# An FFN tile's down product moved behind the second column chunk of gate and up

## The chip, the cores and the metric

One core of a Trainium2 chip runs the whole kernel. The time is device microseconds (us) of one execution. The kernel before was timed three times: 2070.71, 2070.73 and 2072.05 us, median 2070.73 us.

## What is computed

```python
h = _layernorm(x) * (1 + ca) + sa
x = x + ga * attn(h)                 # projections q, kv, a and a scan over the sequence
h = _layernorm(x) * (1 + cb) + sb
gate = fp4_linear(h, w_gate)         # h: 2 x 4096 x 512, w_gate and w_up: 1408 x 512
up   = fp4_linear(h, w_up)
hid  = silu(gate) * up
x = x + gb * fp4_linear(hid, w_down) # w_down: 512 x 1408
```

`fp4_linear` first quantises both operands blockwise (16 values share a scale) to a grid of eight magnitudes and their signs. The change lies in the second half, from `gate` to the last line.

## The kernel before

The first half, "mix", runs over groups of 512 rows and ends near 650 us of the profile. The second half, the FFN, runs over 64 tiles of 128 rows, numbered 0 to 63 over both batches. Each engine has a program of its own with a function `tile` (loops of two tiles a pass, with tiles written out singly at both ends of each batch), and semaphores are all that ties the engines together. Nothing reorders an engine's program: the order of the lines in each `tile` is the order of the work.

What each engine does in its own `tile(i)`, with the lines of the profile:

- **PE** (TensorE). `gate_up(i, n)` for the three column chunks n = 0, 1, 2 of 512, 512 and 384 columns: 12 matmuls for gate and 12 for up (L880), since both operands are kept as a high and a low half and three of the four products are taken. `down(i-2)` is the down product of two tiles back, 33 matmuls of 512 columns (L901). Chunk 0 waits for `xT_loaded`, the turned input of the tile; `down` waits for `hT_loaded`, the turned hidden values. The last matmul of each product raises `gate_ready`, `up_ready` or `down_ready`.
- **ACT** (ScalarE). `x_hi(i+1)` (L701) and `h_hi(i-1)` (L716) make the high halves, then come the silu of the gate chunks (L709) and steps of the quantisation and of the normalisation.
- **DVE** (VectorE). At the start `x_lo(i+1)` (L1173), the low half of the next tile's quantised input, and `h_lo(i-1)` (L1239); then `hidden(i,1)` and `hidden(i,2)` (L1180), silu(gate) times up; then the quantisation of tile i's hidden values from `h_max` (L1186) to `h_quantised` (L1234), with that of the input of tile i+2 in between; at the very end `gate_out(i-1)` (L1246), which takes the down product of tile i-1 out of its PSUM bank, scales it and raises `gated_ready`.
- **POOL** (GpSimd). Small factors, the last step of the input's quantisation (L576), the modulation of a later input (L565, L567) and `ffn_add_x` (L596), which adds the residual to what `gate_out` left.
- **SP** (the queue of all transfers). `turn_x(i+1)` (L417) turns the two halves of the next input by a DMA transpose once `x_lo_ready` is up; then a load, `turn_h(i-1)` (L425) once `h_lo_ready` is up, the store of tile i-2 (L434) and the load of a residual (L430).

So a tile's DVE program runs about one tile behind PE's: when DVE reaches `gate_out(i-2)`, at the end of its own tile i-1, PE is in the middle of its tile i. Directly behind `gate_out(i-2)` in DVE's program stands `x_lo(i+1)`.

The two lines that join the engines around the change are DVE's and SP's:

```python
dve.wait_ge(down_ready, i + 1)     # in gate_out(i), L1246
sp.wait_ge(x_lo_ready, i + 1)      # in turn_x(i), L417
```

Of the kernel before, what the change touches and what calls it, by code (L numbers as in the profile page):

```python
# [57 lines left out]
def adaln_block_kernel(nc, x, w_qkva, gamma, w_gate, w_up, w_down, c, w_mod, out):  # L58
# [23 lines left out]
    with ExitStack() as ctx:  # L82
# [44 lines left out]
        def wait(eng, s, value):  # L127

            if not (isinstance(value, int) and value <= 0):
                eng.wait_ge(s, value)  # L130
# [195 lines left out]
        with nc.Block() as block:  # L326
# [455 lines left out]
            def _(pe):  # L782
# [63 lines left out]
                def turn_mix(i, p, js):  # L846
                    for j in js:
                        if j == 0:
                            pe.wait_ge(mix_ready, CH * (i + 1))
                        wait(pe, x1_ready, NJ * i + j - 1)  # L850
                        for m in range(CH):
                            last = pe.transpose(t_bank[j % 2][:, m * P:(m + 1) * P], mixT[p][:, m, j * P:(j + 1) * P],  # L852
                                                ident[:, :])
                        last.then_inc(mix_turned, 1)
# [19 lines left out]
                def ffn_product(i, p, n, part, dst, ready):  # L874
                    at, w = CHUNKS[n]
                    cut = slice(part * F + at, part * F + at + w)
                    m = 0
                    for k in range(KD):
                        for half, wt in ((0, wgu_hi), (0, wgu_lo), (1, wgu_hi)):
                            last = pe.matmul(dst[n][:, 0:w], xT[p][:, half, k, :], wt[:, k, cut],  # L880
                                             start=(m == 0), stop=(m == 3 * KD - 1))
                            m += 1
                    last.then_inc(ready, 1)

                def gate_up(i, p, n):

                    if n == 0:
                        wait(pe, xT_loaded[p], 8 * (i - p) + 16)
                    wait(pe, hidden_ready, NC * (i - 1) + n + 1)
                    ffn_product(i, p, n, 0, g_bank, gate_ready)  # L890
                    ffn_product(i, p, n, 1, up_bank, up_ready)

                def down(i, p):
                    if isinstance(i, int) and i == 0:
                        pe.wait_ge(x1_ready, NJ * NGA)
                    wait(pe, hT_loaded[p], 8 * (i - p) + 16)
                    wait(pe, gated_ready, i - 1)
                    m = 0
                    for k in range(KF):
                        for half, wt in ((0, wd_hi), (0, wd_lo), (1, wd_hi)):  # L900
                            last = pe.matmul(d_bank[p][:, :], hT[p][:, half, k, :], wt[:, k, :],  # L901
                                             start=(m == 0), stop=(m == 3 * KF - 1))
                            m += 1
                    last.then_inc(down_ready, 1)
# [6 lines left out]
                def tile(i, p, b, first, last, b2, b3):  # L911
                    gate_up(i, p, 0)
                    if isinstance(i, int) and i == 0:
                        turn_mix(NGA - 1, 1, (0, 1))
                    if not (isinstance(i, int) and i < 2):
                        down(i - 2, p)
                    gate_up(i, p, 1)
                    if isinstance(i, int) and i == 0:
                        turn_mix(NGA - 1, 1, (2, 3))
                    gate_up(i, p, 2)  # L920

                tiles(pe, tile)
                down(NTA - 2, 0)
                down(NTA - 1, 1)
# [455 lines left out]
```

## Time and profile before

| | |
|---|---|
| median of the three timed executions | 2070.73 us (2070.71 to 2072.05) |
| profiled execution, first to last instruction | 2073.2 us |
| PE busy | 1963.0 us, 95% |
| DVE busy | 1703.8 us, 82% |
| POOL busy | 1106.1 us, 53% |
| ACT busy | 619.0 us, 30% |
| chain that ended last | PE 44%, issue 15%, DVE 15%, DMA 9%, POOL 7%, SPq 7% |

The profiled execution is one execution under the profiler; its span is 2.5 us above the median of the timed ones. Its page gives no other time for it. Matmuls are pipelined and their ends are modelled, so the distance between two starts tells more than a duration. "Idle" time of an engine is listed with what released it; an engine that is busy 95% may still be held up in every tile by something short.

### The profile page before, as it was taken

Reading aid. Unit: us, or ns where it says so; the run is one execution under the profiler, and the core shown is the slowest. Engines: PE = TensorE matmul, PEld = TensorE weight load, DVE = VectorE, ACT = ScalarE, POOL = GpSimd, SP = SyncE. Lnnn points to the kernel's source line nnn. Section 1 sums busy time; section 2 is a strip of 40 time slices with the busy share of each in tenths; the row PEclk is TensorE's granted clock in tenths of the full one; section 3 lists DMA queues with packets and bytes.
Section 4 is the critical chain, followed back from the end, with each engine's and each line's share of the span. In section 5 each row is a group of like instructions: output and inputs, shape, how many; then the busy total and the mean of one; then the engine's idle time right before and its main releaser. Section 6 shows DMA issues by size and latency. Waiting matters only on the chain.

```text
span 2073.2 us, 27562 instructions
## 1 busy us (share of the span) xinstructions
PE 1963.0 (95%) x9401; PEld 930.4 (45%) x9401; DVE 1703.8 (82%) x2223; ACT 619.0 (30%) x878; POOL 1106.1 (53%) x1083
## 2 busy tenths in 40 slices
PE   4879999998999899999999999999999999999996
PEld 3334444444444444444444444444444444444442
DVE  3767776876866889889899898998988989989884
ACT  2224333333321232232322322223222232232321
POOL 2246464645532565665655656556565565565641
PEclk7989999999999999999999999999999999999998
DMA  7845646465552234343343333433434334333242
GB/s 253 279 105 148 167 143 169 141 154 144 150 133 87 64 75 97 68 89 82 70 100 68 81 89 68 98 75 78 94 68 91 80 70 100 68 85 86 68 93 48
DMA packets 417863, 219.20 MB, mean 106 GB/s; under 512 B 356214, under 2 KB 356226, under 8 KB 417804
## 3 DMA queue, kind: packets, MB, share of 16 engines
q1 hardware_dynamic: 417804, 218.44, 42.4%
q8 instruction: 34, 0.56, 0.1%
q14 instruction: 25, 0.20, 0.0%
HBM read 96.48 MB, written 33.57 MB: 63 GB/s over the span
## 4 chain that ended last, share of the span: by engine, by line
PE 44%; issue 15%; DVE 15%; DMA 9%; POOL 7%; SPq 7%; ACT 2%; DVEq 0%; ACTq 0%; POOLq 0%
PE bank L880 22%; PE bank L901 11%; PE bank L827 8%; DMA arena<-arena 6%; SPq L353 3%; SPq L410 3%; DVE arena L1213 2%; POOL arena L558 2%; POOL arena L576 2%; DVE arena L1173 1%; PE bank L793 1%; DVE arena L1180 1%; DVE arena L1060 1%; PE bank L852 1%; DVE arena L1135 1%
## 5 line engine op out<-in xcount | busy, mean ns | idle before, releaser
L880 PE MATMUL bank<-wgu_hi,arena 128*128 128x512 f16 (+1 forms) x3072 | 877.7, 362 | 23.6 <-DMA arena<-arena 22.6
L880 PE MATMUL bank<-wgu_lo,arena 128*128 128x512 f16 (+1 forms) x1536 | 556.1, 362 | 0.0
L827 PE MATMUL bank<-arena,wq_hi 128*128 128x512 f16 x1536 | 464.9, 385 | 17.1 <-DMA arena<-arena 8.1
L880 PEld LDWEIGHTS bank<-wgu_hi,arena 128*128 128x128 f16 x3072 | 300.9, 98 | 346.9 <-DVE arena L1180 26.6
L901 PE MATMUL bank<-wd_hi,arena 128*128 128x512 f16 x1408 | 431.3, 381 | 15.3 <-DMA arena<-arena 15.3
L827 PE MATMUL bank<-arena,wq_lo 128*128 128x512 f16 x768 | 295.1, 384 | 0.0
L901 PE MATMUL bank<-wd_lo,arena 128*128 128x512 f16 x704 | 267.9, 380 | 0.0
L584 POOL TENSOR_TENSOR arena<-arena,h_minus 128x1 f32<-128x1 f32 x64 | 97.9, 1529 | 317.4 <-DVE arena L1206 317.4
L827 PEld LDWEIGHTS bank<-arena,wq_hi 128*128 128x128 f16 x1536 | 151.5, 99 | 199.2 <-issue 19.8
L722 ACT ACTIVATE arena<-arena 128x1408 f32<-128x1408 f32 x64 | 88.2, 1378 | 501.3 <-DVE arena L1213 501.3
L901 PEld LDWEIGHTS bank<-wd_hi,arena 128*128 128x128 f16 x1408 | 138.3, 98 | 184.4 <-DMA arena<-arena 16.7
L880 PEld LDWEIGHTS bank<-wgu_lo,arena 128*128 128x128 f16 x1536 | 150.6, 98 | 150.8 <-issue 1.4
L596 POOL TENSOR_TENSOR arena<-arena 128x512 f32<-128x512 f32 x64 | 164.4, 2568 | 34.3 <-DVE arena L1246 34.3
L688 ACT ACTIVATE arena<-arena 128x512 f32<-128x512 f32 x64 | 52.1, 814 | 407.8 <-POOL arena L560 407.8
L554 POOL TENSOR_TENSOR arena<-arena,ln_eps 128x1 f32<-128x1 f32 x64 | 33.8, 528 | 251.3 <-DVE arena L1126 251.3
L1239 DVE TENSOR_TENSOR arena<-arena 128x1408 f16<-128x1408 f32 x64 | 152.7, 2386 | 14.8 <-ACT arena L716 14.8
L1180 DVE SCALAR_TENSOR_TENSOR arena<-bank,small,arena 128x512 f32<-128x512 f32 (+1 forms) x192 | 132.3, 699 | 31.8 <-PE bank L880 31.7
L709 ACT ACTIVATE arena<-bank,small 128x512 f32<-128x512 f32 (+1 forms) x192 | 122.6, 639 | 55.1 <-PE bank L880 55.0
L1173 DVE TENSOR_TENSOR arena<-arena 128x512 f16<-128x512 f32 x64 | 66.1, 1032 | 88.7 <-ACT arena L701 88.7
L827 PEld LDWEIGHTS bank<-arena,wq_lo 128*128 128x128 f16 x768 | 76.1, 99 | 93.6 <-issue 5.3
L1060 DVE TENSOR_TENSOR_SCAN arena<-arena,bank 128x512 f32<-128x512 f32 x64 | 81.0, 1265 | 37.0 <-PE bank L827 23.2
L1186 DVE TENSOR_REDUCE arena<-arena 128x88 f32<-128x1408 f32 x64 | 103.7, 1620 | 4.5
(132 smaller groups left out, 2696.3 us busy)
## 6 DMA issues: line engine op xcount, KB each, us to landing
arena<-in_L_attn_x_dram SPq DMA_DIRECT2D x32, 1024.0 KB, 6.6
arena<-x_scratch SPq DMA_DIRECT2D x128, 256.0 KB, 2.7
x_scratch<-arena SPq DMA_DIRECT2D x16, 1024.0 KB, 4.4
out_dram<-arena SPq DMA_DIRECT2D x64, 256.0 KB, 2.2
arena<-in_L_wmod_dram SPq DMA_DIRECT2D x6, 1024.0 KB, 8.8
arena<-in_L_attn_W_qkva_dram SPq DMA_DIRECT2D x1, 3072.0 KB, 15.0
wgu_hi<-in_L_ffn_w_gate_dram SPq DMA_DIRECT2D x1, 2816.0 KB, 13.9
wgu_lo<-in_L_ffn_w_up_dram SPq DMA_DIRECT2D x1, 2816.0 KB, 10.4
```

What stands on the lines that cost most here:

```text
L584: pool.tensor_tensor(fst[:, p, HK], fst[:, p, TWO_P], h_minus[:, 0:1], ALU.mult).then_inc(hq_factor_ready, 1)
L596: pool.tensor_tensor(gated[p], gated[p], x_res[p], ALU.add).then_inc(x2_ready, 1)
L709: act.activation(h[p][:, at:at + w], g_bank[n][:, 0:w], ACT.Silu, scale=col("gate_scale", B)[:, b:b + 1]).then_inc(silu_gate_ready, 1)
L722: act.activation(y_h, h[p], ACT.Copy, scale=2.0 ** -22).then_inc(hq_y_ready, 1)
L827: last = pe.matmul(dst[m % 2][:, :].rearrange("p (j t) -> p j t", j=NJ), w[:, k, at], uT[p][:, half, :, k, :], start=(n == 0), stop=(n == ...
L880: last = pe.matmul(dst[n][:, 0:w], xT[p][:, half, k, :], wt[:, k, cut], start=(m == 0), stop=(m == 3 * KD - 1))
L901: last = pe.matmul(d_bank[p][:, :], hT[p][:, half, k, :], wt[:, k, :], start=(m == 0), stop=(m == 3 * KF - 1))
L1060: dve.tensor_tensor_scan(state[m], decay[m % 2], kv_bank[m % 2][:, :], 0.0 if first else state[m][:, GT - 1:GT], ALU.mult, ALU.add).then_i ...
L1173: dve.tensor_tensor(x_half[p][:, 1, :], xn[p], x_half[p][:, 0, :], ALU.subtract).then_inc(x_lo_ready, 1)
L1180: dve.scalar_tensor_tensor(h[p][:, at:at + w], up_bank[n][:, 0:w], col("up_scale", B)[:, b:b + 1], h[p][:, at:at + w], ALU.mult, ALU.mult) ...
L1186: dve.tensor_reduce(s_h[p], blocks(h[p]), AX.X, ALU.max, apply_absolute_value=True).then_inc(hq_amax_ready, 1)
L1239: dve.tensor_tensor(h_half[p][:, 1, :], h[p], h_half[p][:, 0, :], ALU.subtract).then_inc(h_lo_ready, 1)
```

## The change

In PE's `tile`, the second chunk of gate and up is moved ahead of the down product. No instruction is added or removed, and no other engine's program changes.

```diff
                     gate_up(i, p, 0)
                     if isinstance(i, int) and i == 0:
                         turn_mix(NGA - 1, 1, (0, 1))
+                    gate_up(i, p, 1)
                     if not (isinstance(i, int) and i < 2):
                         down(i - 2, p)
-                    gate_up(i, p, 1)
                     if isinstance(i, int) and i == 0:
                         turn_mix(NGA - 1, 1, (2, 3))
                     gate_up(i, p, 2)
```

PE's instructions of one tile before, from the first matmul of chunk 0 to the first of the next tile (L880 is gate and up, L901 down; each product is shown by its first row, and chunk 0 and the down product by two more of their alternating rows):

```order
L880 MATMUL bank<-wgu_hi,arena 128x512 [waits hidden_ready,xT_loaded1]
L880 MATMUL bank<-wgu_lo,arena 128x512
L880 MATMUL bank<-wgu_hi,arena 128x512 x2
...
L901 MATMUL bank<-wd_hi,arena 128x512 [waits gated_ready,hT_loaded1]
L901 MATMUL bank<-wd_lo,arena 128x512
L901 MATMUL bank<-wd_hi,arena 128x512 x2
...
L880 MATMUL bank<-wgu_hi,arena 128x512 [waits hidden_ready]
...
L880 MATMUL bank<-wgu_hi,arena 128x384 [waits hidden_ready]
...
L880 MATMUL bank<-wgu_hi,arena 128x512 [waits hidden_ready,xT_loaded0]
```

The same tile now:

```order
L880 MATMUL bank<-wgu_hi,arena 128x512 [waits hidden_ready,xT_loaded1]
...
L880 MATMUL bank<-wgu_hi,arena 128x512 [waits hidden_ready]
...
L901 MATMUL bank<-wd_hi,arena 128x512 [waits gated_ready,hT_loaded1]
L901 MATMUL bank<-wd_lo,arena 128x512
L901 MATMUL bank<-wd_hi,arena 128x512 x2
...
L880 MATMUL bank<-wgu_hi,arena 128x384 [waits hidden_ready]
...
L880 MATMUL bank<-wgu_hi,arena 128x512 [waits hidden_ready,xT_loaded0]
```

The 33 matmuls of the down product stand 24 matmuls later in their tile, and the second chunk 33 earlier; the waits that each carries go with it.

DVE's program at the place that waits for the down product, the end of one `tile` and the start of the next, is the same before and now:

```order
L1229 SCALAR_TENSOR_TENSOR arena<-arena 128x1408 [waits hq_sum_ready]
L1234 TENSOR_TENSOR arena<-arena 128x1408 [waits hq_minus_scale_ready,hq_grid_ready]
L1246 SCALAR_TENSOR_TENSOR arena<-bank,arena,gb 128x512 [waits out_stored1,down_scale_ready,down_ready]
L1173 TENSOR_TENSOR arena<-arena 128x512 [waits x_hi_ready]
L1239 TENSOR_TENSOR arena<-arena 128x1408 [waits h_hi_ready]
L1180 SCALAR_TENSOR_TENSOR arena<-bank,small,arena 128x512 [waits up_ready,silu_gate_ready]
L1180 SCALAR_TENSOR_TENSOR arena<-bank,small,arena 128x384 [waits up_ready,silu_gate_ready]
L1186 TENSOR_REDUCE arena<-arena 128x88 [waits hq_minus_scale_ready,hidden_ready]
```

Nothing moved here; L1246 (`gate_out`) waits for `down_ready`, and L1173 (`x_lo`) stands right behind it.

## Rows read from the trace of the kernel before

**Rows 1.** The page, sections 1 and 2: busy time, and granted PE clock by slice.
```profile
PE 1963.0 (95%) x9401; PEld 930.4 (45%) x9401; DVE 1703.8 (82%) x2223; ACT 619.0 (30%) x878; POOL 1106.1 (53%) x1083
...
PEclk7989999999999999999999999999999999999998
```

**Rows 2.** Waits, 740 to 2040 us: us in total, times, longest.
```profile
DVE arena L1173 <- ACT arena L701: 83.7, 58, 1.5
...
PE bank L880 <- DMA arena<-arena: 12.3, 26, 0.5
```

**Rows 3.** The chain that ended last: start us, us, what.
```profile
689.28 6.64 PE bank L880 x24
...
777.69 5.35 PE bank L880 x24
...
1929.23 5.35 PE bank L880 x24
...
1986.13 14.26 PE bank L880 x72
2000.39 7.12 PE bank L901 x33
...
2028.89 9.09 PE bank L880 x48
...
2038.08 0.63 DVE arena L1180
```

**Rows 4.** DVE's timeline: start us, us, instruction [idle before <-releaser].
```profile
1338.30 1.08 DVE L1173 TENSOR_TENSOR arena<-arena 128x512 f16<-128x512 f32 x1 [1.41 <-ACT arena L701]
...
1343.22 1.62 DVE L1186 TENSOR_REDUCE arena<-arena 128x88 f32<-128x1408 f32 x1
...
1357.58 0.75 DVE L1246 SCALAR_TENSOR_TENSOR arena<-bank,arena,gb 128x512 f32<-128x512 f32 x1
1359.73 1.08 DVE L1173 TENSOR_TENSOR arena<-arena 128x512 f16<-128x512 f32 x1 [1.41 <-ACT arena L701]
...
2010.75 0.75 DVE L1246 SCALAR_TENSOR_TENSOR arena<-bank,arena,gb 128x512 f32<-128x512 f32 x1
2011.41 0.68 DVE L1173 TENSOR_TENSOR arena<-arena 128x512 f16<-128x512 f32 x1
...
2030.27 2.23 DVE L1239 TENSOR_TENSOR arena<-arena 128x1408 f16<-128x1408 f32 x1 [0.59 <-ACT arena L716]
...
2049.59 0.74 DVE L1246 SCALAR_TENSOR_TENSOR arena<-bank,arena,gb 128x512 f32<-128x512 f32 x1
```

**Rows 5.** PE's timeline, two starts that waited for a turned operand.
```profile
1304.66 0.39 PE L901 MATMUL bank<-wd_hi,arena 128*128 128x512 f16 x1 [0.51 <-DMA arena<-arena]
...
1342.70 0.39 PE L880 MATMUL bank<-wgu_hi,arena 128*128 128x512 f16 x1 [0.28 <-DMA arena<-arena]
1342.92 0.38 PE L880 MATMUL bank<-wgu_lo,arena 128*128 128x512 f16 x1
```

**Rows 6.** SP's timeline, the two transposes that those starts waited for.
```profile
1298.28 4.37 SPq L425 DMA_TRANSPOSE arena<-arena  x1
...
1339.60 1.25 SPq L417 DMA_TRANSPOSE arena<-arena  x1
```

**Rows 7.** All instructions of line 1173: ns min/median/max, first and last start us.
```profile
L1173 DVE TENSOR_TENSOR arena<-arena x64: 680/1081/1094, 645.9 to 2011.4; 128x512 f16<-128x512 f32 x64
```

**Rows 8.** POOL's timeline beside two of the L1173 in rows 4.
```profile
1360.34 1.60 POOL L567 TENSOR_TENSOR arena<-arena,sbb 128x512 f32<-128x512 f32 x1
...
2011.57 1.65 POOL L596 TENSOR_TENSOR arena<-arena 128x512 f32<-128x512 f32 x1 [3.88 <-DVE arena L1246]
```

**Rows 9.** Windows in mix: us, busy us of PE, PEld, DVE, ACT, POOL, then granted clock.
```profile
517.10:518.50 1.40, 0.00 (x0) 0.00 (x0) 1.36 (x4) 1.40 (x5) 1.32 (x2) 1.00 0.00 0
518.50:530.00 11.50, 11.41 (x56) 5.59 (x57) 11.43 (x12) 6.41 (x13) 7.87 (x8) 1.00 0.31 97
405.05:407.00 1.95, 0.00 (x0) 0.00 (x0) 1.92 (x4) 1.95 (x6) 1.78 (x2) 1.00 0.00 0
407.00:414.00 7.00, 6.94 (x28) 3.25 (x29) 6.65 (x9) 3.74 (x9) 5.51 (x7) 0.76 0.26 101
```

## The prediction

> **What bounds the kernel now.** I read the page first: PE is busy 95% of the span at a granted clock of 0.9 or more of full speed in nearly every slice [rows 1], so in the FFN half I look for what keeps PE from being busy all the time. The chain that ended last gives PE's own time for one tile: 72 gate and up matmuls in 14.26 us and 33 down matmuls in 7.12 us, 21.38 us without any wait [rows 3]. The same chain has two tile starts 53 tiles apart, 777.69 and 1929.23 us: 21.73 us a tile. So a tile waits 0.35 us on average. The waits name it: PE's first gate matmul waits for a DMA, 26 times, 0.5 us at most [rows 2], and that DMA is the transpose of the tile's input.
>
> One such start can be followed backwards. PE starts chunk 0 at 1342.70 [rows 5]; the transpose was issued at 1339.60 [rows 6], 3.10 us earlier; the x_lo before it started at 1338.30 and took 1.08 us [rows 4], 0.22 us before the issue. So **PE's tile starts 4.40 us after DVE starts x_lo**. And x_lo started then because its own input, ACT's x_hi, was late: DVE had been idle 1.41 us [rows 4], and that wait occurs in nearly all tiles, 83.7 us in 58 times [rows 2]. The instruction ahead of x_lo in DVE's program, gate_out, did not wait for anything. This is the point that decides.
>
> **The change, step by step.** Let T be the start of PE's tile i. The instructions are the same, so PE's 21.38 us stay. What moves:
>
> 1. *The second chunk comes 33 matmuls earlier.* Its reader, hidden(i,1), gets its product 7.1 us sooner, but it stands behind x_lo and h_lo on DVE, which end only near T + 22. Gain: nothing. The bank it writes is free: the previous tile's hidden(i-1,1) is over near T, and the chunk starts at T + 5.2.
> 2. *The third chunk* ends where it ended, at the tile's end, so hidden(i,2) is not touched.
> 3. *The down product comes 24 matmuls later.* Its input hT has 5.2 us more time. Of the waits for it one is seen in the rows: issued at 1298.28, PE released at 1304.66, 0.51 us idle [rows 5, 6]. Such a wait in few tiles is removed, but no gain follows if the next step sets the pace.
> 4. *gate_out gets its product later.* Spacing of the matmuls is 7.12 / 33 = 0.2158 us. Before, the down product ended near T + 12.5; now 24 + 24 + 33 = 81 matmuls have to pass: 17.48 us, plus 0.17 us because the last one lasts 0.39 us and not 0.22 [rows 5]: T + 17.65. From the modelled end of a product to the start of the DVE instruction that waited for it takes 0.10 us: 2028.89 + 9.09 = 2037.98 against 2038.08 [rows 3]. So gate_out can start at **T + 17.75**. Before, in the tile with T = 1342.70, it started at 1357.58, T + 14.88 [rows 4]. It is now 2.9 us late.
> 5. *x_lo stands right behind it.* Before it started at 1359.73, T + 17.03, after its 1.41 us of idle time [rows 4]; that idle time covers half of the delay, no more. From gate_out's start to x_lo's, with nothing to wait for, is 0.66 us (2010.75 to 2011.41 [rows 4]): x_lo starts at T + 18.41.
> 6. *How long x_lo takes* is the open price. It took 0.68 to 1.09 us, median 1.08 [rows 7]. In the two tiles in rows 4 the long one ran beside POOL's L567, and the short one had a POOL instruction start only after it [rows 8]. In the new order POOL's L567 should end about 18.7 us after h_max (1360.34 + 1.60 against 1343.22), or some 0.3 us sooner because x_lo no longer interrupts it, and h_max starts about 0.5 us after T: near T + 18.9. So x_lo still meets its last part. I take 1.00 us, nearest to the rows with company, and keep 0.68 and 1.09 as ends.
> 7. *The rest of the ring* is as above: 0.22 us to the issue, 3.10 us until PE starts. The next tile can start at T + 17.65 + 0.10 + 0.66 + 1.00 + 0.22 + 3.10 = **T + 22.73**.
>
> PE itself would be ready at T + 21.38, so this ring, down product to gate_out to x_lo to transpose to the next tile's chunk 0, sets the pace: 22.73 in place of 21.73 us, 1.00 us a tile. Nothing else on the ring is later: x_hi was ready 16.5 us after h_max, that is T + 17.0, 1.4 us ahead of x_lo. DVE loses 2.9 us a tile at gate_out, but PE has lost less, since part was idle before. SP has nothing queued in front of the transpose that waits longer: the store of a tile follows POOL's add, which follows gate_out, and is due behind the next turn_h.
>
> It counts for each tile start that follows a down product, tiles 3 to 63: 61 x 1.00 = 61 us. At the end, h_lo(62) stood at 2030.27 [rows 4]; PE's last tile started at 2037.98 - 21.55 = 2016.43, so it stood at T + 13.8. Now it follows gate_out(61), at T + 18.4. With 2.23 us for itself, 0.2 us to the issue and 6.38 us for hT [rows 5, 6] the down product of tile 62 starts near T + 27.2 and ends near T + 34.5, or 1.3 us later on a fallen clock (6.64 against 5.35 us for 24 matmuls [rows 3]); before, gate_out(62) ran at 2049.59, T + 33.2 [rows 4]. The tail grows by 1.4 to 2.7 us; I take 2, with 0 and 8 as ends. **Sum: 61 + 2 = 63 us.** The profiled execution, 2073.2 us, is 2.5 us above the median of the timed ones; against its own span the forecast is 2136, against the median of 2070.73 it is **2134 us**.
>
> Ends for the unknown terms: 0.68 for x_lo and no time from PE's end to DVE give 22.31 a tile, 61 x 0.58 = 35 us, and no growth at the tail: 2106. With 1.09 and a transpose 0.13 us slower 22.95: 61 x 1.22 + 8 = 82 us, 2153.
>
> The Trainium skill, *TensorE: Matmul & The Clock Gate*, section "Back-to-back issue gap", states about 131 ns per matmul of 512 columns as the sustained pace of such a stream. By it the 81 matmuls would be over in an estimated 10.6 us, before gate_out is due, and the move would cost nothing; the trace has 216 ns for every pair of starts in the chain, so the measured pace decides.
>
> **The rivals.**
>
> *A cheaper ring (chance 0.13).* POOL's adds are over when x_lo comes, and it takes 0.68 us in all tiles. The ring is 22.41 us: 61 x 0.68 + 2 = 43 us, 2114 us. For it: POOL waits less while DVE idles at gate_out. Against: the overlap worked out in step 6.
>
> *The clock falls in every tile (0.03).* PE now stands still for about 1.2 us before each chunk 0 (22.73 - 21.55). If the granted clock fell there, each tile would start with slow matmuls on the ring: 1.29 us for the 24 of tile 2 [rows 3], 61 x 1.29 = 79 us on top, 2213 us. Against: in mix a stretch of 1.40 us without a matmul was followed by a clock of 1.00, and one of 1.95 us by 0.76 [rows 9]; 1.2 us lies below both.
>
> *Faster (0.01).* The waits for hT go, the second chunk is there early, and the start of chunk 0 no longer waits: 61 x 0.35 = 21 us less, 2049 us. Its place is the same gate_out, its point of decision T + 16.27: with the down product over by then, x_lo starts at T + 17.03 as before. It would need 81 matmuls in 16.1 us, 0.199 each, and they take 0.2158.
>
> *No change (0.02).* DVE makes up the delay, since it has 1.41 us of idle time; within 0.2% (about 4 us, what a measurement of this kernel can tell from no change) if gate_out's wait falls wholly into it. Against: 2.9 us are more than 1.41. That the move isn't made at all is excluded by the order of PE's instructions.
>
> **How the numbers follow.** The forecast itself has 0.81, with 2123 to 2146 as its own range (0.2 us a tile either way). The cheaper ring lies just below it, so the range that holds 8 in 10 runs from 2108, near the low ends, to 2153, the high ends, and leaves the clock's case out. Slower by over 0.2% takes the forecast, the cheaper ring and the clock's case: 0.97; within 0.2%: 0.02; faster: 0.01.
>
> **What would show it.** DVE's L1246 should wait for PE's L901 in nearly every tile, some 2.9 us, about 175 us in all, and L1173's 83.7 us of waiting for ACT should be nearly gone. PE's wait for the transpose before L880 should grow to about 1.2 us of idle time in every tile, with starts 22.7 us apart. L1173 at 0.68 us would point to the cheaper ring, a clock below 1.00 between 740 and 2040 us to the clock's case. The prediction is wrong in its reason if gate_out doesn't wait, or waits and tile starts still lie 21.7 us apart.

## The result and the profile after

Timed beside the kernel before on one chip, the changed kernel takes 2137.77 us (median of four, 2133.73 to 2140.21) against 2070.72 us (four, 2068.06 to 2072.05): ratio 1.0323 [1.0302, 1.0345], **67 us slower**. The forecast was 2134 us.

The page after, busy time, and its group of line 1246 (busy, mean ns of one, idle time before it and what ended it):

```profile
PE 1964.2 (92%) x9401; PEld 927.7 (44%) x9401; DVE 1706.1 (80%) x2223; ACT 619.0 (29%) x878; POOL 1034.7 (49%) x1083
...
L1246 DVE SCALAR_TENSOR_TENSOR arena<-bank,arena,gb 128x512 f32<-128x512 f32 x64 | 48.1, 751 | 197.9 <-PE bank L901 197.9
```

The work is that of [rows 1]: PE 1964.2 us in place of 1963.0, DVE 1706.1 in place of 1703.8. (POOL's 1083 instructions were busy for 71 us less, 1034.7 in place of 1106.1; some of them wait less inside their own duration, as seen below.) What is new is waiting, and gate_out does it. The waits after, 740 to 2100 us, in total, times, longest:

```profile
DVE arena L1246 <- PE bank L901: 174.0, 60, 5.6
...
PEld bank L880 <- DVE arena L1180: 82.4, 50, 2.2
...
PE bank L880 <- DMA arena<-arena: 55.0, 43, 1.4
```

In [rows 2] there was no such row for L1246, and x_lo's wait for ACT stood first with 83.7 us; that one is gone. PE waits at the start of chunk 0 for 0.9 to 1.4 us in every tile. The trace puts a part of that down to DVE's L1180, but the L1180 that frees the bank of chunk 0 (`hidden` of that chunk, which DVE does in the middle of its quantisation) ran at 1563.05, 12 us ahead of the start at 1574.93 (both below), so it isn't what ended this wait; the transpose is.

The chain that ended last, after (start us, us, what):

```profile
643.14 7.03 PE bank L880 x24
...
776.47 10.53 PE bank L880 x48
...
1529.34 10.53 PE bank L880 x48
1539.87 7.14 PE bank L901 x33
...
1985.72 10.53 PE bank L880 x48
...
2076.10 10.53 PE bank L880 x48
```

The 48 matmuls of two chunks and the 33 behind them are the new order. The tile starts 776.47 and 1985.72 are 53 tiles apart: **22.82 us a tile, before 21.73** [rows 3]. 61 tiles by 1.09 us are 66 us; first to last tile start is 1432.96 us, before 1366.59, which is 66.4 us more. The tail did not grow: 55.8 us from the last tile's start to the end of the span (2131.9), 56.8 before. The two spans differ by 58.7 us only, because mix happened to end 6.7 us earlier in the execution profiled after.

Windows after (us, busy us of PE, PEld, DVE, ACT, POOL, then granted clock):

```profile
740.00:2100.00 1360.00, 1283.87 (x6258) 607.28 (x6256) 1160.01 (x1534) 375.35 (x473) 685.17 (x703) 1.00 0.35 77
```

The clock stayed at 1.00 (2.4 GHz) through all these stops of 0.9 to 1.4 us. Now one round of DVE's timeline, after:

```profile
1552.55 1.62 DVE L1186 TENSOR_REDUCE arena<-arena 128x88 f32<-128x1408 f32 x1
...
1563.05 0.75 DVE L1180 SCALAR_TENSOR_TENSOR arena<-bank,small,arena 128x512 f32<-128x512 f32 x1
...
1569.82 0.75 DVE L1246 SCALAR_TENSOR_TENSOR arena<-bank,arena,gb 128x512 f32<-128x512 f32 x1 [2.84 <-PE bank L901]
1570.49 1.00 DVE L1173 TENSOR_TENSOR arena<-arena 128x512 f16<-128x512 f32 x1
1571.42 2.69 DVE L1239 TENSOR_TENSOR arena<-arena 128x1408 f16<-128x1408 f32 x1
1574.03 1.26 DVE L1180 SCALAR_TENSOR_TENSOR arena<-bank,small,arena 128x512 f32<-128x512 f32 x2
...
1575.33 1.62 DVE L1186 TENSOR_REDUCE arena<-arena 128x88 f32<-128x1408 f32 x1
```

gate_out waits 2.84 us for the down product, x_lo follows it at once, and h_lo, hidden and the next h_max (L1186) follow x_lo without a pause. In [rows 4] x_lo waited 1.41 us for ACT instead. POOL's timeline of the same moment, and the transpose and the PE start that follow:

```profile
1569.67 1.28 POOL L567 TENSOR_TENSOR arena<-arena,sbb 128x512 f32<-128x512 f32 x1
1570.90 1.73 POOL L596 TENSOR_TENSOR arena<-arena 128x512 f32<-128x512 f32 x1
```

```profile
1571.79 1.25 SPq L417 DMA_TRANSPOSE arena<-arena  x1
```

```profile
1574.93 0.39 PE L880 MATMUL bank<-wgu_hi,arena 128*128 128x512 f16 x1 [1.35 <-DMA arena<-arena]
```

x_lo ends at 1571.49, the transpose is issued 0.30 us later, PE starts 3.14 us after that. All of this is as forecast. One thing reads differently: x_lo used to start ahead of POOL's L567 (1359.73 [rows 4] against 1360.34 [rows 8]), which then took 1.60 us; now L567 starts first and takes 1.28 us. Whether that matters is the question of experiments 2 and 3.

### The profile page after: what moved, and what is told of

The parts are those of the page before. It is cut to its first block, busy times and chain, and to the rows that moved or that the text cites. A ratio compares the mean times of both kernels' runs of the same rounds, so it can differ in the third digit from the quotient of the medians.

```text
span 2131.9 us, 27562 instructions
## 1 busy us (share of the span) xinstructions
PE 1964.2 (92%) x9401; PEld 927.7 (44%) x9401; DVE 1706.1 (80%) x2223; ACT 619.0 (29%) x878; POOL 1034.7 (49%) x1083
## 4 chain that ended last, share of the span: by engine, by line
PE 61%; DVE 13%; DMA 10%; SPq 7%; issue 6%; POOL 2%; DVEq 0%; ACT 0%; POOLq 0%; ACTq 0%
PE bank L880 32%; PE bank L901 21%; DMA arena<-arena 7%; PE bank L827 6%; SPq L353 3%; SPq L410 3%; DVE arena L1173 2%; DVE arena L1239 2%; DVE arena L1060 1%; DMA arena<-in_L_ffn_w_up_dram 1%; PE bank L852 1%; DVE arena L1095 1%; DVE arena L1246 1%; DVE arena L1087 1%; DMA arena<-in_L_ffn_w_down_dram 1%
## 5 line engine op out<-in xcount | busy, mean ns | idle before, releaser
L880 PE MATMUL bank<-wgu_hi,arena 128*128 128x512 f16 (+1 forms) x3072 | 883.2, 363 | 86.3 <-DMA arena<-arena 65.4
L880 PE MATMUL bank<-wgu_lo,arena 128*128 128x512 f16 (+1 forms) x1536 | 556.9, 363 | 0.0
L880 PEld LDWEIGHTS bank<-wgu_hi,arena 128*128 128x128 f16 x3072 | 301.3, 98 | 416.2 <-DVE arena L1180 85.3
L901 PE MATMUL bank<-wd_hi,arena 128*128 128x512 f16 x1408 | 431.7, 381 | 11.5 <-DMA arena<-arena 11.5
L901 PE MATMUL bank<-wd_lo,arena 128*128 128x512 f16 x704 | 268.3, 381 | 0.0
L901 PEld LDWEIGHTS bank<-wd_hi,arena 128*128 128x128 f16 x1408 | 138.4, 98 | 180.2 <-DMA arena<-arena 12.4
L880 PEld LDWEIGHTS bank<-wgu_lo,arena 128*128 128x128 f16 x1536 | 150.7, 98 | 150.7 <-issue 1.9
L1246 DVE SCALAR_TENSOR_TENSOR arena<-bank,arena,gb 128x512 f32<-128x512 f32 x64 | 48.1, 751 | 197.9 <-PE bank L901 197.9
L1239 DVE TENSOR_TENSOR arena<-arena 128x1408 f16<-128x1408 f32 x64 | 169.4, 2648 | 0.2 <-ACT arena L716 0.2
L1180 DVE SCALAR_TENSOR_TENSOR arena<-bank,small,arena 128x512 f32<-128x512 f32 (+1 forms) x192 | 128.8, 696 | 11.7 <-PE bank L880 11.7
L596 POOL TENSOR_TENSOR arena<-arena 128x512 f32<-128x512 f32 x64 | 110.9, 1733 | 42.4 <-DVE arena L1246 42.4
L1186 DVE TENSOR_REDUCE arena<-arena 128x88 f32<-128x1408 f32 x64 | 103.7, 1620 | 4.5
```

What stands on the lines that cost most here:

```text
L596: pool.tensor_tensor(gated[p], gated[p], x_res[p], ALU.add).then_inc(x2_ready, 1)
L1180: dve.scalar_tensor_tensor(h[p][:, at:at + w], up_bank[n][:, 0:w], col("up_scale", B)[:, b:b + 1], h[p][:, at:at + w], ALU.mult, ALU.mult) ...
L1186: dve.tensor_reduce(s_h[p], blocks(h[p]), AX.X, ALU.max, apply_absolute_value=True).then_inc(hq_amax_ready, 1)
L1239: dve.tensor_tensor(h_half[p][:, 1, :], h[p], h_half[p][:, 0, :], ALU.subtract).then_inc(h_lo_ready, 1)
L1246: dve.scalar_tensor_tensor(gated[p], d_bank[p][:, :], fst[:, p, DSC], gb[:, b, :], ALU.mult, ALU.mult).then_inc(gated_ready, 1)
```

## The experiments

Ratios are to the kernel before on the same chip, with 95% intervals. "Pace" is the distance of tile starts 6 and 59 divided by 53. T is the start of PE's tile. The diffs show only the calls that move; conditions, some arguments and the tiles written out at the ends are left out.

**1. Is it gate_out that passes the delay on?** Two kernels take gate_out off the way to the transpose. In the first, DVE does x_lo ahead of it; in the second, gate_out and all that follows it run one tile later, so that its product is long there.

```diff
# e1_swap: the change, and in DVE's tile
                 x_lo(i + 1)
+                gate_out(i - 2)
                 h_lo(i - 1)
...
-                gate_out(i - 1)          # was last in the tile
```

> The changed kernel with DVE's gate_out moved behind x_lo: gate_out(i-2) stands between x_lo(i+1) and h_lo(i-1) and no longer at the end of the tile before. Theory (the late down product holds gate_out, and x_lo is queued behind it): x_lo starts about T + 17 again, when x_hi is ready, gate_out then waits hardly at all, and its 0.66 us now lie on DVE's way from x_lo to h_max: about 22.1 us a tile, 2093 us in all (2075 to 2110), 30 to 60 us less than the changed kernel. Rival (PE's tile start is held by the hidden values or by DVE's sum of work, not by gate_out): hidden comes later still, so 2137 us or more.

```diff
# e5_lag: the change, and
-                gate_out(i - 1)          # DVE, end of the tile
+                gate_out(i - 2)
-                ffn_add_x(i - 1)         # POOL; its factor for gate_out and, on SP, the store and the residual's load move with it
+                ffn_add_x(i - 2)
```

> The changed kernel, PE's order as changed, but what follows the down product runs one tile later: gate_out(i-2) at the end of DVE's tile i in place of tile i-1, and with it POOL's add and factor, the store and the residual's load. Theory (only the wait at gate_out costs, not the order on PE): gate_out finds its product ready, x_lo waits for x_hi as before, 21.7 us a tile; 2062 to 2076 us. Rival (the order on PE costs by itself, through its banks or the waits of chunk 1): 2130 us or more.

Measured: e1_swap 2067.92 us, 0.9982 [0.9969, 0.9994], pace 21.69; e5_lag 2067.8 us, 0.9995 [0.998, 1.001], pace 21.70. Either way **the whole loss is gone with PE's new order still in place**. So PE's order costs nothing by itself; gate_out in front of x_lo costs it all. For e1_swap the expected 2093 us was a miss, on the good side: the 0.66 us of gate_out between x_lo and h_lo were counted as lost. Its waits, 740 to 2040 us:

```profile
DVE arena L1173 <- ACT arena L701: 122.1, 58, 2.2
...
DVE arena L1246 <- PE bank L901: 6.9, 2, 5.3
```

x_lo waits for ACT again as in [rows 2], and gate_out waits for PE in two tiles only. The 0.66 us are free because h_lo, behind them, has to wait in any case. One tile of e1_swap, DVE's timeline and then POOL's:

```profile
1358.31 0.74 DVE L1246 SCALAR_TENSOR_TENSOR arena<-bank,arena,gb 128x512 f32<-128x512 f32 x1
1358.97 2.03 DVE L1239 TENSOR_TENSOR arena<-arena 128x1408 f16<-128x1408 f32 x1
```

```profile
1357.92 1.60 POOL L567 TENSOR_TENSOR arena<-arena,sbb 128x512 f32<-128x512 f32 x1
```

h_lo (L1239) ends at 1361.00, 1.48 us after POOL's L567 (1359.52). In the kernel before it starts sooner after x_lo, takes longer, and ends at 1363.42, again 1.48 us after L567 (1360.34 + 1.60 = 1361.94 [rows 8]):

```profile
1361.00 2.42 DVE L1239 TENSOR_TENSOR arena<-arena 128x1408 f16<-128x1408 f32 x1 [0.18 <-ACT arena L716]
```

It is so in 48 tiles of 48 in either kernel. gate_out fits into the time that h_lo spends waiting for L567; the next experiment shows what that wait is.

The control has the swap with the old order of PE:

> The kernel before with the same swap on DVE as e1_swap (gate_out(i-2) between x_lo(i+1) and h_lo(i-1)), PE's order as before. Theory (once gate_out is out of x_lo's way, PE's order decides nothing): the same time as e1_swap within 4 us, 2064 to 2072 us. Rival (e1_swap gained because of both edits together): this one stays at 2070 us or goes above while e1_swap's pace of 21.69 us a tile isn't reached.

2070.45 us, 0.9992 [0.9981, 1.0002], pace 21.71: the swap itself is worth nothing.

**2. Does the loss grow with the delay?** The down product is put behind 12, 18 or 21 matmuls of the second chunk in place of 24.

```diff
# e3_half; e8_eighteen and e9_twentyone cut the up half after 6 and 9 matmuls
                 gate_up(i, p, 0)
+                ffn_product(i, p, 1, 0, g_bank, gate_ready)
                 down(i - 2, p)
-                gate_up(i, p, 1)
+                ffn_product(i, p, 1, 1, up_bank, up_ready)
```

> The kernel before with the down product moved by only 12 matmuls: behind the gate half of chunk 1, ahead of its up half. Theory (a delay counts only past the 1.4 us that DVE idles for x_hi anyway): the product ends near T + 15.1, gate_out is due at T + 14.9, so it waits 0.3 us and x_lo is not late; within 4 us of before, 2067 to 2075 us. Rival (each matmul of delay costs its share): half of the whole move's 67 us, about 2104 us.

> The kernel before with the down product moved by 18 of the 24 matmuls: behind the gate half of chunk 1 and the first 6 of its up half. Theory (nothing is lost until the product ends later than about T + 16.3): the product ends at T + 16.36, gate_out starts near T + 16.45 and x_lo near T + 17.1, as late as before; within 5 us of before, 2067 to 2076 us. Rival (loss in proportion): 18/24 of 67 us, 2121 us.

> The same with 21 of the 24 matmuls. Theory: 78 x 0.2158 + 0.17 = T + 17.0, gate_out T + 17.07, x_lo T + 17.73, the next tile 4.4 us later at T + 22.1: 0.37 us a tile over before, 61 times, 23 us: 2094 us (2084 to 2104). Rival (loss in proportion): 21/24 of 67 us, 2129 us.

Measured: 12 matmuls 2070.42 us, 0.9993 [0.9978, 1.0008], pace 21.73; 18 matmuls 2068.05 us, 0.9987 [0.9969, 1.0004], pace 21.74; 21 matmuls 2130.32 us, **1.0282 [1.0242, 1.0322]**, pace 22.81. The first two are as the ring has it, which has slack for them. The third is a miss by 36 us, and it refuted the ring as the only account: the down product ends 0.65 us sooner than in the change, yet the pace is the same, 22.81 against 22.82. A loss in proportion to the delay gives about the right time for 21 matmuls, but it would have to show half of it at 12. It is a step between 18 and 21. DVE's timeline in e9_twentyone, and then POOL's:

```profile
1504.63 1.62 DVE L1191 TENSOR_REDUCE arena<-arena 128x88 f32<-128x1408 f32 x1
...
1521.26 0.75 DVE L1251 SCALAR_TENSOR_TENSOR arena<-bank,arena,gb 128x512 f32<-128x512 f32 x1 [2.19 <-PE bank L903]
1521.93 1.64 DVE L1178 TENSOR_TENSOR arena<-arena 128x512 f16<-128x512 f32 x1
...
1527.40 1.62 DVE L1191 TENSOR_REDUCE arena<-arena 128x88 f32<-128x1408 f32 x1
```

```profile
1521.75 1.27 POOL L567 TENSOR_TENSOR arena<-arena,sbb 128x512 f32<-128x512 f32 x1
```

Line 1178 is x_lo here. It starts 0.18 us behind POOL's L567, takes 1.64 us in place of 0.68 and ends 0.55 us after L567 has ended (1523.57 against 1523.02). In the change's rows above it starts 0.82 us behind L567, takes 1.00 and ends 0.54 us after it. **The end of x_lo hangs on L567, not on the down product.** In e8_eighteen x_lo is still in its old place, behind L565 and ahead of L567 (DVE, then POOL):

```profile
1547.92 0.75 DVE L1251 SCALAR_TENSOR_TENSOR arena<-bank,arena,gb 128x512 f32<-128x512 f32 x1 [1.60 <-PE bank L903]
1548.59 0.89 DVE L1178 TENSOR_TENSOR arena<-arena 128x512 f16<-128x512 f32 x1
```

```profile
1547.66 1.27 POOL L565 TENSOR_TENSOR arena<-arena,one_cb 128x512 f32<-128x512 f32 x1
1549.01 1.60 POOL L567 TENSOR_TENSOR arena<-arena,sbb 128x512 f32<-128x512 f32 x1
```

It ends at 1549.48, again 0.55 us after the POOL instruction that ran when it started, which is L565 here (1548.93). L567 then pays, with 1.60 us, and h_lo behind x_lo pays in turn, since it waits for L567 as in the kernel before; neither is new.

**3. Take L567 out of the way.** The last step of POOL's modulation (L567) is put behind `ffn_add_x`; both are POOL's, and nothing else is moved. It is tried on 21 matmuls, on the change and, as control, on the kernel before.

```diff
# e10_21_pool (on e9_twentyone), e11_after_pool (on the change), e12_before_pool (on before)
                 ffn_adaln(i + 3)         # now without its last step, L567
                 ffn_add_x(i - 1)
+                ffn_adaln_add(i + 3)     # L567
```

> e9_twentyone (21 matmuls) with POOL's second modulation step (L567) moved behind its residual add, which waits for gate_out, so that it can't run ahead of x_lo. Theory formed after e9_twentyone (the full loss comes when x_lo starts after POOL's L567 and waits until that has ended; the ring of 22.8 us a tile is h_max, POOL's steps, L567's end, x_lo, h_lo, hidden, h_max, without the down product in it): x_lo takes 0.68 us, the next tile starts near T + 17.73 + 0.68 + 3.4 = 21.8 us; 2076 us (2066 to 2086). Rival (the late product itself costs 1.0 us a tile): 2130 us as e9_twentyone.

> The changed kernel (24 matmuls) with the same move on POOL. Theory: now the ring of the prediction is left, down product, gate_out, x_lo of 0.68 us, transpose, chunk 0: T + 18.4 + 0.68 + 3.36 = 22.45 us a tile, 0.72 us over before; 2116 us (2106 to 2124), and 0.65 us a tile above e10_21_pool, the three matmuls. Rival (as predicted, the late product alone sets 22.7 or more): 2130 us or more.

> Control: the kernel before with the same move on POOL. x_lo starts ahead of L567 there anyway, so the move should change little: 2062 to 2076 us. If it is far faster or slower, e10 and e11 have to be read against it and not against before.

Measured: e10_21_pool 2080.08 us, 1.0039 [1.0022, 1.0057], pace 21.87; e11_after_pool 2117.19 us, 1.0205 [1.0178, 1.0232], pace 22.52; e12_before_pool 2072.13 us, 0.9999 [0.9986, 1.0013], pace 21.74. All instructions of x_lo in the change, in e9_twentyone and in e11_after_pool (ns min/median/max):

```profile
L1173 DVE TENSOR_TENSOR arena<-arena x64: 680/980/1196, 639.2 to 2072.2; 128x512 f16<-128x512 f32 x64
```

```profile
L1178 DVE TENSOR_TENSOR arena<-arena x64: 681/1610/1748, 638.9 to 2068.1; 128x512 f16<-128x512 f32 x64
```

```profile
L1179 DVE TENSOR_TENSOR arena<-arena x64: 679/681/1079, 643.6 to 2058.4; 128x512 f16<-128x512 f32 x64
```

In the last, x_lo finds no POOL instruction running and takes 0.68 us; so it does in e10_21_pool. (In e12_before_pool it still comes behind L565 and takes 1.08 us, as before.) Then the delay does count matmul by matmul: e11_after_pool's pace lies 0.65 us above e10_21_pool's, and 3 matmuls are 3 x 0.2158 = 0.65 us. With L567 in its old place the same 3 matmuls are worth nothing (22.81 and 22.82).

**4. The opposite ends.** The down product last in the tile (one execution), and first in it. For the latter the kernel before takes e5_lag's later gate_out, and PE's down product is that of three tiles back, ahead of chunk 0.

```diff
# e4_down_last
                 gate_up(i, p, 1)
-                down(i - 2, p)
                 gate_up(i, p, 2)
+                down(i - 2, p)
```

> The kernel before with the down product moved behind all three chunks, to the end of PE's tile. Theory (the ring is down product, gate_out, x_lo, transpose, next tile's chunk 0): the product ends at T + 21.55, and the next tile can't start before T + 21.55 + 0.10 + 0.66 + 1.0 + 0.22 + 3.10 = 26.6 us: 4.9 us a tile over before, some 300 us more, 2370 us, and up to 2480 if PE's 5 us of standing still lowers its clock. Rival (the loss goes with the place of a chunk only): a further 50 to 70 us on the changed kernel's, about 2200 us.

```diff
# e6_down_first (before, with the lag of e5_lag)
+                down(i - 3, 1 - p)
                 gate_up(i, p, 0)
-                down(i - 2, p)
                 gate_up(i, p, 1)
```

> The opposite move, made possible by one more tile of delay: PE runs down(i-3) ahead of chunk 0 of tile i, then chunks 0, 1 and 2; gate_out, add, store and residual run a tile later as in e5_lag. Theory (PE's 0.35 us a tile are a wait for the turned input at chunk 0; with the down product in front that input has 7.1 us more): no wait there, DVE's own round of 21.43 us from h_max to h_max sets the pace, PE's 21.38 close under it; 61 x 0.3 = 18 us less than before, 2052 us (2046 to 2058). Rival (DVE waits for PE at hidden and not PE for the input, so the place of the down product doesn't matter): 2064 to 2071 us as e5_lag.

e4_down_last: 2478.06 us in its one execution, pace 28.42; a single execution gives no interval, but the time lies at the top of what was expected, where the clock falls as well. Its windows, and the waits in them, 740 to 2400 us:

```profile
740.00:2400.00 1660.00, 1378.24 (x6140) 625.21 (x6139) 1126.89 (x1526) 363.80 (x468) 675.98 (x701) 0.92 0.28 63
```

```profile
DVE arena L1246 <- PE bank L901: 508.7, 58, 9.8
...
PE bank L880 <- DMA arena<-arena: 210.2, 43, 5.2
```

e6_down_first: **2046.29 us, 0.9874 [0.9854, 0.9893]**, pace 21.43, 1.3% less than before and so faster than both kernels. Its waits, 740 to 2000 us (L1181 is x_lo, L887 chunk 0):

```profile
DVE arena L1181 <- ACT arena L708: 84.0, 58, 1.5
...
PEld bank L887 <- DVE arena L1188: 9.8, 24, 0.6
PEld bank L887 <- DMA arena<-arena: 2.3, 8, 0.4
```

The transpose of the input has the 7.12 us of a down product to land in, and PE's wait for it is all but gone. Of the 0.35 us a tile that the prediction laid to that wait (its row in [rows 2] holds only 12.3 us of about 21), 0.30 are gone with it. What is left is DVE's round: x_lo waits for ACT's x_hi as before.

## Why the prediction was right, and where its reason fell short

The loss by the place of the down product and of L567 (pace in us, ratio):

| matmuls ahead of it | L567 ahead of `ffn_add_x` | L567 behind it |
|---|---|---|
| 0 | 21.73 (before) | 21.74, 0.9999 |
| 12 | 21.73, 0.9993 | |
| 18 | 21.74, 0.9987 | |
| 21 | 22.81, 1.0282 | 21.87, 1.0039 |
| 24 | 22.82, 1.0323 (the change) | 22.52, 1.0205 |

*Steps 1 to 3* held as far as the runs show: no product of the second or third chunk gained or lost anything, and e5_lag, with the same order of PE and no late gate_out, is as fast as before.

*Step 4* held. gate_out starts at T + 17.79 (1569.82 - 1552.03, the tile's start in the trace, 0.52 us ahead of its h_max; median of 48 tiles T + 17.70); forecast T + 17.75. Its waits are 174.0 us in 60 tiles, 2.9 us each; forecast 2.9 us and about 175. The spacing behind it held too, with 33 matmuls in 7.14 us; but 0.216 us is the spacing of 512 columns, not of "every pair of starts in the chain": the 72 matmuls in 14.26 us, a third of them with 384 columns, come to 0.198.

*Step 5* held: x_lo at T + 18.46, forecast T + 18.41.

*Step 6* had the right number for the wrong kind of thing. x_lo takes 0.98 us (median), forecast 1.00, and it meets L567, as forecast. That the number came out is partly luck: 1.00 was taken for a length that runs from wherever x_lo starts, and from a start 0.65 us earlier, in e9_twentyone, the length is 1.61 (median). The step read [rows 4, 8] as "the long one ran beside POOL's L567"; in fact L567 was the one that waited there, and x_lo's 1.08 us came from L565 ahead of it, which stands in none of the prediction's rows:

```profile
1358.99 1.27 POOL L565 TENSOR_TENSOR arena<-arena,one_cb 128x512 f32<-128x512 f32 x1
```

It ends at 1360.26, x_lo 0.55 us later (1359.73 + 1.08 = 1360.81 [rows 4]). In 48 tiles out of 48, in each of four kernels, x_lo ends 0.55 us after the end of the POOL instruction that was running when it started: L565 before and in e8_eighteen, L567 in the change and in e9_twentyone. Medians of such tiles (those of e11_after_pool besides), counted from the last h_max ahead of x_lo:

| | x_lo starts | L567 | x_lo ends | to the next h_max | round |
|---|---|---|---|---|---|
| before | 16.51 | 17.12 to 18.72 | 17.59 | 4.14 | 21.73 |
| e8_eighteen | 16.56 | 17.13 to 18.73 | 17.60 | 4.05 | 21.65 |
| e9_twentyone | 17.31 | 17.12 to 18.39 | 18.94 | 3.83 | 22.78 |
| the change | 17.96 | 17.12 to 18.39 | 18.94 | 3.83 | 22.78 |
| e11_after_pool | 17.96 | 19.73 to 22.38 | 18.64 | 3.83 | 22.47 |

Before, x_lo starts 0.6 us ahead of L567 and goes between L565 and L567. Once gate_out has made it miss that place, it ends at h_max + 18.94, whether it was ready at 17.31 or at 17.96, and DVE then runs 3.83 us to the next h_max without a pause. (Inside these 3.83 us h_lo takes its turn behind POOL's next instruction, so they are the same in the last three rows.)

**Step 7 is the one that failed**: "this ring, down product to gate_out to x_lo to transpose to the next tile's chunk 0, sets the pace". The pace of the change is that of another ring: h_max, the quantisation on DVE and POOL, L567, x_lo, h_lo, hidden, the next h_max, 18.94 + 3.83 = 22.77 us. The down product isn't in it. It is only what makes x_lo late enough to stand behind L567. The predicted ring is real, but shorter: with L567 moved it is what remains, and there its sums are good: 22.41 us for x_lo at 0.68 (the "cheaper ring"), measured 22.52 in e11_after_pool; 0.65 less, 21.76, measured 21.87 in e10_21_pool. Of the change's 1.09 us a tile, 0.79 stay when L567 is moved; the other 0.30 are x_lo's wait for L567. The forecast 22.73 came within 0.1 us of 22.82 because its 1.00 us for x_lo happened to hold that wait at 24 matmuls: with the 0.98 us measured, step 7's sum is 22.71. At 21 matmuls the same sum is a miss, 0.35 us a tile over before, where 1.08 were measured.

*The tail* was forecast at +2 us, with 0 to 8 as ends, and was about -1 (55.8 against 56.8 us): mis-sized, and without weight. gate_out(62) was late as forecast, at T + 34.3 in place of T + 33.2. But h_lo(63) behind it started only 0.3 us later, since before it had waited for ACT there, and was shorter, 1.62 us in place of 2.04; and the last down product took 9.2 us at a granted clock of 0.79, before 10.05 us at 0.72.

*The rivals.* The cheaper ring did not come about in the change, for the reason given against it. The clock's case is refuted by 1.00 in the windows after; it did come about in e4_down_last, whose stops before chunk 0 are up to 5.2 us long and whose clock is 0.92. "Faster" and "no change" fell with gate_out's 2.9 us; at 18 matmuls, the cover that "no change" counted on was in fact enough: x_lo starts 0.05 us later than before and ends at the same time, since it waits for L565 in either case.

The 0.11 us by which e10_21_pool and e11_after_pool lie above their sums are two small terms behind x_lo: in 48 tiles of each the transpose is issued 0.26 us after x_lo's end and PE starts 3.18 us after that (medians), where the prediction had 0.22 and 3.10 from one tile. What sets L567's own place, at h_max + 17.12 in all kernels of the table but the last, no run shows.

## What to carry to other kernels

Before a product is moved later, follow its reader: not the wait of the reader itself (2.9 us here) but what stands behind it in the same program and whom that releases; e1_swap and e5_lag lose nothing, with the same late product. Where the delayed instruction takes turns with one of another engine, ask which of the two now starts first: the loss is then a step, nothing at 18 matmuls and all of it at 21, and a test at half the delay (e3_half) says nothing about the whole. And a sum that comes out right has only been tested at one point; moving the product by 3 matmuls tested the ring that the sum was made of.

## What the runs showed of the hardware

x_lo, a DVE instruction with two inputs in SBUF, and the POOL instructions beside it did not run side by side, they took turns. x_lo takes 0.68 us when no POOL instruction is running (e11_after_pool) and 1.64 us when it starts 0.18 us after L567; it ends 0.55 us after the POOL instruction ahead of it whether it started early or late in it. L567 takes 1.27 us when it is first and 1.60 us behind x_lo. h_lo, with two inputs in SBUF as well, ends 1.48 us after L567 (before and e1_swap). In the profile such a wait is part of the duration, not idle time. The Trainium skill says so in *SBUF — State Buffer*, sections "SBUF: two separate sides" and "Who interferes with whom": a VectorE instruction with two SBUF inputs contends with a GpSimd instruction that reads SBUF, and whichever starts first holds the shared ports to its end. These traces agree on the turns, with those numbers; they do not show the ports. gate_out, which takes one of its two large inputs from a PSUM bank, keeps its 0.74 to 0.75 us beside L567 (e1_swap, e9_twentyone). What had not been expected is the size of it in a loop: an instruction that comes 0.75 us later (16.56 to 17.31 us after h_max) ends 1.34 us later (17.60 to 18.94), and every following round pays again.
